# A transformer layer on eight cores: chunk 0 normed by tiles, its keys projected ahead of its queries, and all orders set anew

### Which function is being tuned?

```python
def attn(x):                                   # x (4, 1024, 256), 16 heads of 16
    q = x @ W_DQ.T @ W_UQ.T
    c_kv = x @ W_DKV.T                         # 64 wide
    k, v = c_kv @ W_UK.T, c_kv @ W_UV.T
    p = softmax(causal(q k^T / 4))
    return (p v) @ W_O.T + b_O

def ffn(x):                                    # inner width 1024
    x = fwht(x * SU_ug) / 64
    x = silu(x @ W_gate.T * s_gate) * (x @ W_up.T * s_up)
    x = fwht(x * SU_dp) / 64
    return x @ W_down.T * s_down

x = x + layernorm(attn(layernorm(x)))
x = x + layernorm(ffn(layernorm(x)))
```

### What does the change do?

Chunk 0 is normed in two tiles of 128 tokens, each with its own statistics, root and scaling, where one step did both. In the list of chunks the two halves of chunk 0's keys come ahead of its queries; this list sets the order in which they are projected, split into parts and spread. The due times, the slacks, the order of the early loads, the caps on PSUM banks, some modelled durations and the warm-up matmuls have new values.

```diff
-CHUNKS = [(which, a, dt) for a in range(NH) for which, dt in (("q", 0), ("k", 0), ("k", 1))]
+CHUNKS = [(which, a, dt) for a in range(NH) for which, dt in ((("k", 0), ("k", 1), ("q", 0)) if a == 0 else (("q", 0), ("k", 0), ("k", 1)))]
...
 WINDOWS = {
-    "project": [(-2716.3, -7090.4), (-4755.5, -5249.6), (-2039.4, -4227.4), (770.5, 2447.9)],
...
+    "project": [(2334.5, -1175.6), (-4914.7, -4402.3), (-1732.0, -2166.1), (1258.7, 2786.5)],
...
-FOLD_FROM, FOLD_STEP = 1815.3, 140.1
-MIX_FROM, MIX_STEP, LATER_FROM, D_FROM = -405.1, -248.2, -212.4, -468.8
-EARLY = [("x load", 0), ("id load",), ("uq load",), ("x load", 1), ("x load", 2), ("wdkv load",), ("mask load",), ("x load", 3), ("uv load",), ("kv load",), ("ones load",), ("h load",)]
...
+FOLD_FROM, FOLD_STEP = 2383.8, 280.3
+MIX_FROM, MIX_STEP, LATER_FROM, D_FROM = -497.7, -203.6, 38.6, -67.8
+EARLY = [("x load", 0), ("id load",), ("kv load",), ("x load", 1), ("wdkv load",), ("uq load",), ("x load", 3), ("uv load",), ("x load", 2), ("ones load",), ("h load",), ("mask load",)]
...
-SLACK = {"PE": 23.0, "ACT": 186.0, "DVE": 111.0, "Pool": 272.0, "SP": 1670911.0, "FFN": 1000000000.0}
...
+SLACK = {"PE": 97.0, "ACT": 47.0, "DVE": 125.0, "Pool": 2009.0, "SP": 158.0, "FFN": 1000000000.0}
...
-WARM_UP = {("xt", 0): 9, ("xt", 1): 5, ("xt", 2): 2, ("ckv", 0): 2, ("q", 1, 0): 5, ("wq",): 3, ("v", 0, 0): 2, ("v", 1, 0): 1, ("v", 2, 0): 1, ("v", 3, 0): 1}
+WARM_UP = {("xt", 0): 16, ("ckv", 0): 2, ("ckv", 1): 2, ("k", 2, 0): 3, ("k", 3, 0): 3, ("q", 0, 0): 1, ("q", 1, 0): 6, ("wq",): 3}
...
-CAPS = {"sa": 4, "st": 4, "gu": 7, "pv": 3}
+CAPS = {"sa": 4, "st": 3, "gu": 4, "pv": 2}
...
-        put("project", a, [("xt", a), ("ckv", a), ("q", a, 0)] + [("k", a, dt) for dt in range(DT)])
+        put("project", a, [("xt", a), ("ckv", a)] + [(which, a, dt) for which, b, dt in CHUNKS if b == a])
...
                 if kind == "ln1 root":
                     a, = rest_
-                    pool.wait_ge(summed["ln1"], turn[("ln1 sums",) + rest_] + 1)
                     tiles = slice(TK * a, TK * (a + 1))
+                    if not a:
+                        for t in range(TK):
+                            pool.wait_ge(summed["ln1"], t + 1)
+                            root("ln1", slice(t, t + 1))
                     if a:
+                        pool.wait_ge(summed["ln1"], turn[("ln1 sums",) + rest_] + TK)
                         nc.gpsimd.tensor_scalar(minus_mean1[:, tiles], mv["ln1"][:, tiles, 0], -1.0, None, ALU.mult).then_inc(scaled_mean, 1)
-                    root("ln1", tiles)
-                    if a:
+                        root("ln1", tiles)
...
                     dve.wait_ge(xk_loaded[a], 16)
...
+                    groups = [range(TK * a, TK * (a + 1))] if a else [range(t, t + 1) for t in range(TK)]
+                    for tiles in groups:
+                        for t in tiles:
+                            last = moments("ln1", t, xk[:, t, :])
+                        done = step_done(last)
+                        dve.wait_ge(dve_done, done)
+                        aggregate("ln1", slice(tiles.start, tiles.stop))
                 if kind == "ln1 norm":
                     a, = rest_
-                    dve.wait_ge(rooted["ln1"], turn[("ln1 root",) + rest_] + 1)
-                    for t in range(TK * a, TK * (a + 1)):
+                    for t in range(TK):
+                        dve.wait_ge(rooted["ln1"], t + 1)
```

More of the change, by code:

```diff
@@ L80 @@
 WINDOWS = {
-    "project": [(-2716.3, -7090.4), (-4755.5, -5249.6), (-2039.4, -4227.4), (770.5, 2447.9)],
[L82 to L86, removed]
-}
-FOLD_FROM, FOLD_STEP = 1815.3, 140.1
-MIX_FROM, MIX_STEP, LATER_FROM, D_FROM = -405.1, -248.2, -212.4, -468.8
-EARLY = [("x load", 0), ("id load",), ("uq load",), ("x load", 1), ("x load", 2), ("wdkv load",), ("mask load",), ("x load", 3), ("uv load",), ("kv load",), ("ones load",), ("h load",)]
-LATER_STEP = 22.1
-IDENT_FROM = 394.2
-STAY = 947.8
-SLACK = {"PE": 23.0, "ACT": 186.0, "DVE": 111.0, "Pool": 272.0, "SP": 1670911.0, "FFN": 1000000000.0}
+    "project": [(2334.5, -1175.6), (-4914.7, -4402.3), (-1732.0, -2166.1), (1258.7, 2786.5)],
+    "values": [(7698.3, 4319.5), (3853.7, 7637.1), (2314.4, -2636.3), (-8083.3, -7818.8)],
+    "maxima": [(164.1, -4861.3), (2076.9, -4299.2), (86.9, 905.2), (-1032.3, 462.5)],
+    "scores": [(-729.2, -5681.3), (-1250.1, 165.6), (-502.8, 1463.7), (1103.0, -1711.7)],
+    "context": [(-4715.0, 154.0), (1288.3, 4768.8), (-13500.7, -17.6), (2329.3, 1645.4)],
+    "ffn": [(7166.0, 7475.6), (675.8, 3443.3), (1794.7, 3631.0), (-871.6, -7933.0)],
+}
+FOLD_FROM, FOLD_STEP = 2383.8, 280.3
+MIX_FROM, MIX_STEP, LATER_FROM, D_FROM = -497.7, -203.6, 38.6, -67.8
+EARLY = [("x load", 0), ("id load",), ("kv load",), ("x load", 1), ("wdkv load",), ("uq load",), ("x load", 3), ("uv load",), ("x load", 2), ("ones load",), ("h load",), ("mask load",)]
+LATER_STEP = 2.8
+IDENT_FROM = 284.3
+STAY = 1311.3
+SLACK = {"PE": 97.0, "ACT": 47.0, "DVE": 125.0, "Pool": 2009.0, "SP": 158.0, "FFN": 1000000000.0}
 TAIL = {"PE": 205.0, "ACT": 140.0, "DVE": 125.0, "Pool": 95.0, "SP": 100.0}
@@ L222 @@
 BY_QUERIES = {
-    "wo": (0, 865), "x2t": (0, 225), "had": (0, 960), "x2t copy": (52, 214), "had copy": (52, 214), "shifted": (0, 420),
+    "wo": (0, 865), "x2t": (0, 225), "had": (0, 960), "x2t copy": (52, 214), "had copy": (52, 214), "shifted": (0, 500),
     "turn": (200, 330), "back": (90, 145), "wo add": (66, 860), "lna sums": (0, 220), "lna add": (0, 515),
@@ L253, in took @@
     if kind == "ln1 root":
-        return 1100 if op[1] else 600
+        return 1100 if op[1] else 560
+    if kind == "ln1 sums":
+        return 1050 if op[1] else 1280
+    if kind == "ln1 norm":
+        return 420
     if kind in BY_QUERIES:
@@ L262, in took @@
         "wq copy": 800, "wd scale": 850, "max hi": 160, "max cast": 510, "signed": 1140,
-        "ln1 sums": 1050, "ln1 norm": 650, "ln1 apply": 560, "mid": 350, "cast": 290, "join": 128, "max rest": 200,
+        "ln1 sums": 1050, "ln1 norm": 650, "ln1 apply": 1010, "mid": 350, "cast": 350, "join": 128, "max rest": 200,
         "gate": 610, "up": 610, "dn sums": 770, "dn centre": 540, "add": 420,
-        "mix": 1220, "signs": 1440, "share": 330, "keep": 250, "clip": 1250, "ident": 250, "low": 630, "max low": 310, "ln1 root": 600, "lna root": 600, "lna shift": 800,
+        "mix": 1220, "signs": 1440, "share": 330, "keep": 250, "clip": 1100, "ident": 250, "low": 630, "max low": 310, "ln1 root": 600, "lna root": 600, "lna shift": 800,
         "lnx root": 600, "lnf root": 600, "wd fold": 1360,
@@ L277, in transfer @@
         return (210, 430)[op[1]] * copies(op[1], op[3])
-    return {"x load": 900, "uq load": 2700, "kv load": 500, "uv load": 500, "wdkv load": 330, "id load": 1300, "h load": 400, "mask load": 250, "ones load": 800, "more ones load": 800, "w load": 1950,
-            "g load": 1950, "d load": 2150, "s load": 150, "s spread": 2000, "o load": 900, "xr load": 1100, "max load": 100, "out": 420}[kind]
+    if op == ("x load", 0):
+        return 1200
+    return {"x load": 850, "uq load": 3300, "kv load": 500, "uv load": 500, "wdkv load": 330, "id load": 1300, "h load": 400, "mask load": 250, "ones load": 800, "more ones load": 800, "w load": 2050,
+            "g load": 2050, "d load": 2700, "s load": 150, "s spread": 2600, "o load": 900, "xr load": 1100, "max load": 100, "out": 420}[kind]
 WAY = (1100, 550)
@@ L948, in _ @@
                     a, = rest_
-                    pool.wait_ge(summed["ln1"], turn[("ln1 sums",) + rest_] + 1)
                     tiles = slice(TK * a, TK * (a + 1))
+                    if not a:
+                        for t in range(TK):
+                            pool.wait_ge(summed["ln1"], t + 1)
+                            root("ln1", slice(t, t + 1))
                     if a:
+                        pool.wait_ge(summed["ln1"], turn[("ln1 sums",) + rest_] + TK)
                         nc.gpsimd.tensor_scalar(minus_mean1[:, tiles], mv["ln1"][:, tiles, 0], -1.0, None, ALU.mult).then_inc(scaled_mean, 1)
-                    root("ln1", tiles)
-                    if a:
+                        root("ln1", tiles)
                         pool.wait_ge(scaled_mean, 2 * rooted_ln1 + 1)
-                        pool.wait_ge(rooted["ln1"], n + 1)
+                        pool.wait_ge(rooted["ln1"], n + TK)
                         nc.gpsimd.tensor_tensor(minus_mean1[:, tiles], minus_mean1[:, tiles], rstd["ln1"][:, tiles], ALU.mult)\
```

### What did one profiled run look like?

How to read it: one execution, slowest core, us unless ns; L and a number is a source line. 1 busy time by engine, 2 the same in 40 slices (tenths; PEclk the granted TensorE clock), 3 DMA queues, 4 the chain that set the end, 5 groups by cost and what they waited for, 6 DMA issues and landing times.

```text
span 155.4 us, 4623 instructions; the slowest of 8 cores (151.3 to 155.4 us)
## 1 busy us (share of the span) xinstructions
PE 143.3 (92%) x1827; PEld 114.2 (73%) x1827; DVE 95.1 (61%) x235; ACT 75.6 (49%) x196; POOL 83.6 (54%) x156
## 2 busy tenths in 40 slices
PE   6799599939999999999999999999999999999980
PEld 2366367637654775699789777999999999899960
DVE  1462115839879979977799999766002137843353
ACT  3018935440684774624891671429989502202200
POOL 1236799999399597997863533305566603210011
PEclk9999999996999999999999999999999999999998
DMA  3776985454341699602100000000000000010000
GB/s 100 212 237 160 234 197 137 114 151 122 95 58 17 166 314 343 128 17 72 37 4 2 4 4 0 0 5 4 4 0 4 4 4 0 0 67 0 4 34 34
DMA packets 12825, 12.01 MB, mean 77 GB/s; under 512 B 1758, under 2 KB 10878, under 8 KB 12798
## 3 DMA queue, kind: packets, MB, share of 16 engines
q1 hardware_dynamic: 12804, 11.72, 28.3%
HBM read 6.16 MB, written 0.52 MB: 43 GB/s over the span
## 4 chain that ended last, share of the span: by engine, by line
PE 80%; ACT 6%; DVE 4%; DMA 4%; issue 3%; POOL 1%; POOLq 0%; DVEq 0%
PE psum_X L1449 19%; PE psum_X L1393 11%; PE psum_X L1410 11%; PE psum_X L1367 10%; PE psum_X L1461 7%; PE psum_X L1374 3%; PE psum_X L1435 2%; PE psum_X L1420 2%; PE psum_X L1272 2%; PE psum_X L1336 2%; PE psum_X L1320 2%; DMA xk<-x_keys 2%; PE psum_X L1308 2%; PE psum_X L1287 2%; PE psum_X L1278 2%
## 5 line engine op out<-in xcount | busy, mean ns | idle before, releaser
L1146 DVE TENSOR_REDUCE row_max<-psum_X 128x1 f32<-128x512 f32 (+3 forms) x76 | 45.2, 652 | 5.0 <-PE psum_X L1374 4.7
L1059 ACT ACTIVATE probs<-psum_X 128x512 f32<-128x512 f32 x80 | 37.7, 590 | 13.5 <-PE psum_X L1393 12.4
L1449 PE MATMUL psum_X<-hx,wug 128*128 128x128 f32 x256 | 31.7, 278 | 0.0
L1449 PEld LDWEIGHTS psum_X<-hx,wug 128*128 128x128 f32 x256 | 30.1, 192 | 0.9 <-issue 0.4
L906 POOL TENSOR_TENSOR probs<-probs,keep 128x256 f32<-128x256 f32 x32 | 23.3, 729 | 2.7
L1367 PE MATMUL psum_X<-k_stack,q_stack 96*64 96x512 bf16 (+1 forms) x160 | 21.8, 353 | 2.6 <-DMA q_stack<-q_parts 2.6
L904 POOL TENSOR_SCALAR probs<-probs 128x256 f32<-128x256 f32 x32 | 12.9, 402 | 18.0 <-ACT probs L1059 17.9
L1393 PE MATMUL psum_X<-q_stack,k_stack 99*128 99x128 bf16 (+1 forms) x320 | 20.0, 214 | 0.2 <-ACT probs L1059 0.2
L1393 PEld LDWEIGHTS psum_X<-q_stack,k_stack 99*128 99x128 bf16 x320 | 17.3, 98 | 3.6 <-issue 2.2
L1410 PE MATMUL psum_X<-probs,v_ones 128*32 128x128 f32 (+1 forms) x640 | 19.1, 264 | 0.0
L1410 PEld LDWEIGHTS psum_X<-probs,v_ones 128*32 128x32 f32 x640 | 15.9, 110 | 3.5 <-issue 2.0
(11 more groups left out here) (99 smaller groups left out, 196.8 us busy)
## 6 DMA issues: line engine op xcount, KB each, us to landing
k_stack<-k_parts SPq DMA_DIRECT2D x24, 128.0 KB, 2.8
q_stack<-q_parts SPq DMA_DIRECT2D x24, 64.0 KB, 2.4
xk<-x_keys SPq DMA_DIRECT2D x4, 256.0 KB, 6.7
wd<-w_down_t SPq DMA_DIRECT2D x2, 512.0 KB, 6.7
wug<-w_gate_t SPq DMA_DIRECT2D x2, 512.0 KB, 8.3
wug<-w_up_t SPq DMA_DIRECT2D x2, 512.0 KB, 9.4
probs<-w_q SPq DMA_DIRECT2D x1, 512.0 KB, 6.5
xr<-x_own SPq DMA_DIRECT2D x2, 256.0 KB, 8.6
```

What stands on the lines that cost most here:

```text
L1059: nc.scalar.activation(probs[:, slot, h:h + heads, first:WIDTH], scores, ACT.Exp, scale=DH ** -0.5)\
L1146: nc.vector.tensor_reduce(of[:, columns], src[:, 0:pairs * keys].rearrange("p (i n) -> p i n", i=pairs), AX_X, ALU.max).then_inc(psum_take ...
L1449: last = nc.tensor.matmul(psum[bank][:, WIDTH * jj:WIDTH * (jj + 1)], wug[:, c, j0:j0 + P], hx[:, qt, c], start=(c == 0), stop=(c == DT - 1))
```

### How long did it take before?

| what | value |
| --- | --- |
| median of 3 runs | 158.48 us (155.94 to 159.55) |
| time of the profiled execution | 157.22 us |
| its span on the slowest core (core 7) | 155.4 us |
| spans of the other seven cores | 151.3 to 152.6 us |
| TensorE (PE) busy | 143.3 us, 92% |
| VectorE (DVE) busy | 95.1 us, 61% |
| GpSimd (POOL) busy | 83.6 us, 54% |
| ScalarE (ACT) busy | 75.6 us, 49% |
| matmuls of zeros, line 1272 | 31, 11.0 us |

### Faster or slower?

Run time went up by 2.6%.

The changed kernel takes 160.46 us (median of 4 runs, 159.6 to 160.84), the kernel before 157.62 us (4 runs): a ratio of 1.0255, 95% interval 1.0161 to 1.0348. So it is slower, clear of the noise; whether by more than 2% the interval leaves open. Ratios and their intervals are computed from undisturbed runs alone and the medians from all, so a ratio can differ from the quotient of the medians beside it.

A forecast was written before the change was run, and what follows sets the result against it. The prediction took TensorE to bound the kernel from about 40 us on. From 158.5 us it took 2.0 (q_stack wait), 1.0 (clock) and 1.0 (xT wait) and added 0.7 (warm-ups): 155.2 us, range 152.2 to 159.2.

The forecast's parts named there:

- TensorE bounds the kernel from 40 us on: From about 40 us TensorE is busy 19.38 of 20 us, so time can change almost only in the first 40 us.
- With keys first, `ckv`, the start of chunk 0's keys, runs some 3 us earlier: At the start of chunk 0, ckv, at 11.78 us behind the 2.96 us of wq, can start some 3 us earlier.
- So strips leave earlier and the first scores come earlier, filling holes: In the first 40 us, key strips leave before query strips; earlier scores fill TensorE's waits of 1.8 and 2.6 us.
- The wait for strips gives back 2.0 us: Of TensorE's 2.6 us wait for the strips of q_stack, 2.0 us would be saved.
- The clock gives back 1.0 us: After the q_stack wait the clock is 0.79 over 8 us, worth 1.7 us at most; 1.0 us is counted.
- The wait for xT gives back 1.0 us: Of TensorE's 1.8 us wait for xT in the first 40 us, 1.0 us would be saved.
- The warm-ups cost 0.7 us: Warm-up matmuls, 36 instead of 31, add 0.7 us, since most of them fall into idle time.
- The norm by tiles is worth nothing: Norming chunk 0 by tiles brings transposes forward, but sixteen zero matmuls now stand ahead of them; nothing is counted.
- The rival: Strip wait moves to a later chunk, the clock falls on some core: about 159.3 us; no chance of its own given.

### Why was the prediction wrong?

The prediction was 155.2 us, faster by 2%, with a range up to 159.2. The kernel takes 160.46 us, slower by a factor of 1.0255 (1.0161 to 1.0348).

**The main cause is that the new order brings the first row maxima late.** It puts the queries and keys of chunk 2 ahead of the first row maxima on TensorE; with the maxima late, projections of chunk 3 come ahead of their transposition, and strips of chunk 2's queries ahead of their load in SyncE's queue (on the one core compared, five DMAs that take 3.94 us). The first scores then run at 41.3 us instead of 36.1 (medians over the cores of one profile each), 5.2 us later, and the span grows by 4.9 us, from 152.3 to 157.2 (medians too): what comes behind the first scores takes as long as before. The time grew by less, 157.62 to 160.46 us, since it goes by the slowest core, and one core was late before (155.4 us, with first scores at 40.15). Until then TensorE has little but tiles for the row maxima, which VectorE drains no faster than it reduces (5.94 of 6 us busy from 34 to 40 us), and ScalarE has almost nothing (1.29 us instead of 4.29). On four of the eight cores of the profile the clock halves at 40 to 43 us, which costs some 1 us on these cores (the three with the longest fall take 116.0 to 116.5 us from their first scores to the end, the four without one 114.6 to 115.5). With the old chunks 0 and 1 and the old warm-ups, and the new order only from the compressed keys (`ckv`) of chunk 2 on, the kernel took 160.62 against 156.89 us, a ratio of 1.0246, with first scores at 40.6 us; its cores that kept the clock were 2.7 us longer. With the old order up to about 60 us and the new one only behind that, first scores came at 36.5 us, the ratio was 1.0096, and the cores that kept the clock lost nothing. The difference between these two kernels lies between 24 and 60 us alone; of the 1.0246, then, what lies behind 60 us, with the norm by tiles, may be up to 1.0096 of its own, and the 2.7 us at full clock are the late maxima's. The maxima, their transposition and their load moved together in these kernels, and which of the three weighs most was not run.

**The moved matmuls of zeros can cost as much, but their share here is not shown.** In the old order, the new warm-ups, with the norm by tiles, gave 1.0218 (159.7 against 156.89 us), with six of eight cores losing the clock at 17 to 18 us; the ten cores that kept it over all runs had a median span of 152.1 us, 0.4 us over those of before. In the profile of the changed kernel two cores show this dip, one of them with a clock of 0.53 from 18 to 20 us; with late maxima and the old warm-ups two cores show it as well. The two losses don't add up: each alone measured some 2%, and the whole change 2.55%. That they overlap because both delay the first scores (37.3 us with the new warm-ups alone, 40.6 us with late maxima alone, 41.3 us with both) is argued, not shown. How much the warm-ups add inside the changed kernel stays open: the one hybrid with earlier maxima and the new warm-ups took 163.28 us, and there four steps of GpSimd's came in one piece ahead of keys that were waited for.

The steps of the prediction:

- *TensorE bounds the kernel from 40 us on, so time comes or goes almost only in the first 40 us.* This held for the place of the cause: the new order up to about 60 us, with the old one behind it, carried 1.0235, and the time from the first scores to the end is the same before and after. Part of the price falls a little later, in the clock between 40 and 50 us (0.66 on the slowest core).
- *With keys first, `ckv`, the start of chunk 0's keys, runs some 3 us earlier.* It did: 8.63 against 11.78 us (the two slowest cores).
- *So strips leave earlier and the first scores come earlier, filling holes.* **This is the step that failed.** The first scores came 5.2 us later, at 41.3 instead of 36.1. The last strip of chunk 0 lands at 24.8 instead of 23.6 us: a chunk's scores need queries and keys, and the queries went later, as their weights land at 9.6 instead of 7.6 us and `wq` runs at 11.33 instead of 8.46. And the first scores need the row maxima besides, whose place is set by the due times, not by chunk 0's strips. The constants point there: the first due time of the `maxima` of block 0 went from -2127.0, ahead of the -2039.4 at which chunk 2's projections began, to 164.1, behind their new -1732.0. The prediction weighed none of these times; no run changed this one line alone. Keys first alone, with its early loads, gave a ratio of 1.0068 (1.0009 to 1.0126), with first scores at 38.8 us.
- *The wait for strips gives back 2.0 us.* It was 2.6 us on one core, the slowest, whose first scores ran at 40.15 us; on the other seven they ran at 35.5 to 36.7 us, with spans of 151.3 to 152.6 us. The wait did go, but the first scores of all eight cores then ran at 39.7 us or later, and all eight became as slow as that one (155.4 us, now 155.2 to 157.8).
- *The clock gives back 1.0 us.* The sign was wrong. Six of eight cores lost the clock after the change, at 18 or at 40 to 43 us.
- *The wait for xT gives back 1.0 us.* It grew from 1.8 to 2.4 us (the two slowest cores).
- *The warm-ups cost 0.7 us, for five more of them.* In the old order, with the norm by tiles, the new ones cost 0.4 us on cores at full clock, and a ratio of 1.0218 with the clock that most cores lost. The term counted matmuls, and what mattered there was where they stand.
- *The norm by tiles is worth nothing.* It was never run alone; with it and the new warm-ups, the cores at full clock had a median of 152.1 against 151.7 us, so the two together cost some 0.4 us there.
- *The rival, that the new orders move the wait to a later place and the clock falls again, 159.3 us.* This came nearest, and slower by over 2% had a chance of 0.11. What was waited for was not strips but the maxima, and it was not "some core" that lost the clock but six of eight.

### What carries over to other kernels?

When a change resets the order of steps, write down for the first long chain that leaves the busiest engine (here maxima on VectorE, a transposition, a split, a load, the scores) what stands ahead of each link after the change; a busy share of 93% hides that the chain starts late. Then split the span at the end of that chain: here the time behind the first scores stayed the same, which showed where to look. Read a hole on several cores before counting it as gain, since the time is that of the slowest core and its trace may show a hole that the others don't have. Judge matmuls that only keep the clock by the granted clock behind them, core by core, and not by the time that they take.

The Trainium skill, "Perfetto Trace Analysis", section "Optimization Strategies", asks to work on the engines that block the critical path while the matmul engine waits. The stretch from 34 us to the first scores of the slowest core is such a one: VectorE was 5.94 of the 6 us up to 40 us busy and ScalarE 1.29, and TensorE then waited 1.7 us.

### What did the runs show of the hardware?

- The same instructions on the eight cores are granted different clocks. With the new warm-ups alone, core 4 had 0.54 from 17 to 24 us and core 7 had 1.00; the spans were 157.6 and 151.5 us. Since the time is that of the slowest of eight, one such core is enough: in each of the four runs of that kernel three to seven cores had a mean clock under 0.99.
- Where a handful of matmuls of zeros stands bears on this. With them moved, and the norm by tiles, the mean clock of all cores was 0.988 instead of 0.993, and the ratio 1.0218.
- Two cores of the changed kernel went through nearly the same stretch with another outcome: core 0, 5.47 us busy from 34 to 40 us, had 0.66 in the next ten; core 6, 5.13 us busy in the same six, kept 1.00. Right before the first scores they differ: the four cores that lost the clock at 40 to 43 us had waited there for 1.3 to 1.7 us, the four that did not for 0.1 to 0.7 us. In the kernel with late maxima and everything else old up to 60 us it was 1.1 to 2.1 us on the six that lost it then and 0.6 and 0.9 us on the other two. This wait does not decide it in every kernel: in the changed kernel with chunk 0's queries put first again, a core lost the clock at 43 us after a wait of 0.1 us there.
